# The second four units of a convolution are loaded whole, at the end of the stage before, instead of channel by channel during it

## The edit

The early loads of the second bank (units 4 to 7) are taken out of the loop: six that were issued 8 parts ahead of channel 7, one for channel 6 and one for channel 7 at its end. Units 4 to 7 are loaded by `load_unit`, two transfers of 512 KB each, right after the last early load of the first bank, which waits for the store of channel 7's first tile. The semaphore counts in `unit_loaded` follow.

```diff
+EARLY_LOADED = 4
@@ unit_loaded
-            if u < EARLY_U:
-                return first_loaded[u // (EARLY_U // 2)], 16 * C
-            before = u // UN - (u % UN < EARLY_U)
+            if u < EARLY_LOADED:
+                return first_loaded[0], 16 * C
+            before = u // UN - (u % UN < EARLY_LOADED)
             return yin_loaded[u % UN], 32 * before + 16 * len(windows(u))
@@ block.sync
-            EARLY = {PARTS * (CHUNKS - TILES) - 2 * LEAD + m: (1, m) for m in range(NCH - GROUP_CH)}
-            EARLY |= {PARTS * (CHUNKS - TILES) + m: (0, m) for m in range(NCH - GROUP_CH)}
+            EARLY = {PARTS * (CHUNKS - TILES) + m: (0, m) for m in range(NCH - GROUP_CH)}
             LATE = PARTS * CHUNKS - LEAD
-            EARLY |= {LATE - 2: (0, NCH - 2), LATE - 1: (1, NCH - 2)}
+            EARLY |= {LATE - 2: (0, NCH - 2)}
@@
                     sp.wait_ge(*tile_stored(CHUNKS - TILES))
-                    for bank in range(2):
-                        load_channel(bank, NCH - 1)
+                    load_channel(0, NCH - 1)
+                    for u in range(EARLY_LOADED, EARLY_U):
+                        load_unit(u)
```

## What the kernel has to compute

```python
# x: (8, 8, 1024, 1024) float32, one image per core
x = x + _L0_conv_ref(_gn(x), L0_conv_w)                        # depthwise 13x13
x = x + _L1_conv_ref(_gn(x), L1_conv_weight, L1_conv_bias)     # 3x3, 8 -> 8 channels
return x
```

## The kernel as it stood

| | value |
|---|---|
| time, median of 3 | 599.87 us |
| profiled execution, its time | 605.08 us |
| profiled execution, span of its slowest core (6) | 603.2 us |
| spans of the eight cores | 593.1 to 603.2 us |
| TensorE busy | 527.9 us (88%) |
| VectorE busy | 504.3 us (84%) |
| ScalarE busy | 410.9 us (68%) |
| moved by DMA | 158.32 MB, mean 262 GB/s |
| chain that ended last | PE 36%, DMA 34%, DVE 18% |

### One profiled run, no edit

One profiled execution on the slowest core, in us unless ns is written; L12 is line 12 of the kernel. 1 busy time (PEld: TensorE's weight loads), 2 busy tenths in 40 slices (PEclk: granted clock), 3 DMA queues, 4 the chain that ended last, 5 costly groups with the idle time before them and its releaser, 6 DMA issues.

```text
span 603.2 us, 8078 instructions; the slowest of 8 cores (593.1 to 603.2 us)
## 1 busy us (share of the span) xinstructions
PE 527.9 (88%) x2914; PEld 237.5 (39%) x2914; DVE 504.3 (84%) x584; ACT 410.9 (68%) x453; POOL 130.9 (22%) x69
## 2 busy tenths in 40 slices
PE   0009999999999999999999999489999999998996
PEld 0003343334443434444344443135555555444453
DVE  3779999889999899998889874389888878876894
ACT  0036776787877686877868783399888756767770
POOL 1305234434425243444444310000000000000000
PEclk9999999999999999999999999779999999999999
DMA  8995999999999999985578999999999999999966
GB/s 220 312 260 143 307 269 286 247 267 249 274 223 268 255 251 285 217 225 131 152 176 191 262 241 233 245 290 271 319 335 333 332 329 330 346 334 316 337 223 216
DMA packets 112270, 158.32 MB, mean 262 GB/s; under 512 B 6511, under 2 KB 85231, under 8 KB 112231
## 3 DMA queue, kind: packets, MB, share of 16 engines
q1 hardware_dynamic: 39298, 91.75, 56.0%
q10 hardware_dynamic: 72933, 66.06, 37.5%
HBM read 74.82 MB, written 67.11 MB: 235 GB/s over the span
## 4 chain that ended last, share of the span: by engine, by line
PE 36%; DMA 34%; DVE 18%; SPq 5%; issue 3%; ACT 3%; DVEq 0%; ACTq 0%
PE acc L473 24%; DMA x<-y 13%; PE acc L489 6%; DVE halves L850 6%; DMA mixed<-y 6%; DMA x<-in_xb 5%; DMA y<-yst 4%; DVE xbn L769 3%; PE acc L554 3%; DMA halves_y<-y 3%; DVE yst L863 3%; DMA sides<-halves 3%; SPq L294 2%; DMA mixed<-mixed 2%; SPq L350 2%
## 5 line engine op out<-in xcount | busy, mean ns | idle before, releaser
L473 PE MATMUL acc<-halves,both_weights 128*128 128x512 f16 x1152 | 262.5, 384 | 7.9 <-DVE both_weights L843 5.6
L554 PE MATMUL acc<-x,sign 128*128 128x512 f16 x584 | 177.1, 385 | 13.1 <-ACT x L703 6.6
L473 PEld LDWEIGHTS acc<-halves,both_weights 128*128 128x128 f16 x1152 | 109.0, 98 | 155.9 <-issue 26.9
L850 DVE SCALAR_TENSOR_TENSOR halves<-x,gain,halves 128x1040 f16<-128x1040 f32 x64 | 95.5, 1493 | 16.1 <-ACT halves L601 15.9
L922 DVE TENSOR_TENSOR x<-halves,x 128x2048 f16<-128x2048 f32 (+2 forms) x39 | 83.9, 2153 | 20.6 <-ACT x L682 20.3
L435 POOL TENSOR_TENSOR mixed<-x 128x1040 f32<-128x1040 f32 x32 | 64.6, 2018 | 154.5 <-DVE halves L850 144.5
L863 DVE SCALAR_TENSOR_TENSOR yst<-acc,unscale,halves_y 128x1024 f32<-128x1024 f32 x64 | 81.6, 1277 | 12.8 <-DMA y<-yst 11.7
L769 DVE BATCH_NORM_STATS2 xbn<-x 128x6 f32<-128x508 f32 (+1 forms) x128 | 79.1, 669 | 15.5 <-DMA x<-in_xb 15.2
L618 ACT ACTIVATE square_buf<-yst,unlevel 128x1024 f16<-128x1024 f32 x64 | 72.8, 1137 | 27.5 <-DVE yst L863 27.5
L435 POOL TENSOR_TENSOR x<-x 128x1040 f32<-128x1040 f32 x32 | 65.9, 2060 | 65.0 <-DVE halves L850 56.3
L609 ACT ACTIVATE halves_y<-acc,level,unscale 128x1024 f32<-128x1024 f32 x32 | 38.5, 1203 | 60.4 <-PE acc L491 34.2
(11 more groups left out here) (97 smaller groups left out, 440.0 us busy)
## 6 DMA issues: line engine op xcount, KB each, us to landing
y<-yst ACTq DMA_DIRECT2D x31, 1024.0 KB, 9.6
x<-in_xb SPq DMA_DIRECT2D x56, 520.0 KB, 7.2
y<-yst ACTq DMA_DIRECT2D x21, 896.0 KB, 11.4
x<-y SPq DMA_DIRECT2D x31, 448.0 KB
sides<-halves SPq DMA_DIRECT2D x96, 130.0 KB, 5.7
x<-y SPq DMA_DIRECT2D x18, 512.0 KB, 11.2
y<-spare_out ACTq DMA_DIRECT2D x7, 896.0 KB, 11.8
y<-both_weights ACTq DMA_DIRECT2D x6, 896.0 KB, 10.7
```

Source lines behind the costliest of these rows:

```text
L473: mm = nc.tensor.matmul(sums(part)[:, a:a + 4, :], wt[k % 2][:, w:w + P], part_rows(src[r])[:, a:a + 4, j:j + J_OUT], start=starts and j = ...
L554: mm = nc.tensor.matmul(out, wt, src[:, c0 + tap - 1:c1 + tap - 1, 1:1 + J_OUT], start=first, stop=last)
L850: nc.vector.scalar_tensor_tensor(out=part_rows(lo[m % RING]), in0=part_source(n, part), scalar=gain[g % 2][:], in1=part_rows(hi[m % RING]) ...
```

## Expected

It took backlogged DMA engines at the end of stage 1 and nearly full ones in stage 2 as the bound. 7 us lost against about 4.5 us credit gave 2.5 us slower: 602.4 us, range 594.5 to 607.5 us.

## On the chip

Change in run time: +2.3%.

The changed kernel takes 613.61 us (median of 4 runs, 612.92 to 614.68) against 599.65 us: a ratio of 1.0233, 95% interval 1.0200 to 1.0266. It is slower by 14.0 us. The profiled execution took 612.92 us (605.08 before) with a span of 611.1 us on core 2 (603.2 before), and the eight cores' spans average 607.0 us, where they averaged 598.7. The bytes moved are the same, 158.32 MB. A few executions of the kernels in the experiments fell in a slower state of the chip, in which one die shows a lower granted clock; all medians and ratios here are of the others.

A forecast was written before the change was run, and what follows sets the result against it.

The forecast's parts named there:

- What bounds the kernel there: End of stage 1: DMA backlogged, share 1.08 at 221 GB/s; stage 2: DMA nearly full, 316 to 349 GB/s.
- The start of stage 2, 8 us earlier through a store 10 us shorter: End of stage 1: channel 7's first-tile store some 10 us shorter than 24.30 us, so stage 2 starts some 8 us earlier.
- VectorE's waits for tile stores: Before stage 2: taking six 512 KB transfers out from 320 us on should remove these waits; no separate size given.
- the lead: In stage 2: the 8 us gained at its start is eaten by longer waits for loads later on.
- The first term: From 320 us to the first bank's first loads: about a quarter of 29 us was spare DMA time, 7 us lost.
- The second term: Stage 2 and end of stage 1: about 4.5 us won back from DMA share 0.96 and less crowding.
- The strongest way to the other side: Stage 2 loads paced by buffers and latency, not DMA throughput: about 594 us; faster by over 0.2% had chance 0.34.

The follow-up runs named there:

- the first experiments: The first four follow-up runs, edits of the changed kernel or the kernel before, all on one chip, where the kernel before took 599.83 us.

## Review

### Why the prediction was right in its direction and wrong in its size

**The main cause.** The change made the kernel 14.0 us slower. It takes six loads of 512 KB out of a stretch, 320 to 350 us, in which the DMA engines had room for them, and puts them where the DMA engines are full. The rate of the first stretch fell from 247 to 149 GB/s (mean of the eight cores), 2.95 MB, and from 350 to 560 us it was 311.0 GB/s before and 310.6 GB/s after: nothing was made up. With the four units' loads left out the kernel took 595.6 us, with them early 599.7 us, with them late 613.6 us: the same bytes cost about 4 us in one place and 18 us in the other.

**What bounds the kernel there** (DMA engines full at the end of stage 1 and in stage 2): right over the whole of stage 2. Three orders of the late loads and the last tile's store took much the same: the changed kernel 613.6 us, the store on ScalarE's queue 613.7 us, the store ahead of unit 7's loads 612.4 us. In the last of them VectorE no longer waited for that store at unit 4, and units ran 12 us ahead, until one wait of 13.9 us for a load and the copy behind it gave all of it back. Between 418 and 492 us of the profile before the change the units do follow each other every 5.28 us with TensorE as what they wait for. A reading that was not tested is that the units loaded ahead carry the kernel there, and the backlog of the DMA engines is felt later.

**The start of stage 2, 8 us earlier through a store 10 us shorter:** overestimated. The store of channel 7's first tile took 21.5 us instead of 24.3: the first bank's loads (units 0 to 3) are still issued from 346 us on, and the DMA share is still 1.06 to 1.12 from 350 us on. VectorE's waits for tile stores before stage 2 were to go away and fell from 11.7 to 6.9 us. Stage 2's first split began at 388.4 instead of 393.3 us, 4.9 us earlier, 0.7 us after the statistics were ready where it had been 3.3. That the lead would be eaten later was right.

**The failed steps.** The forecast was a sum of two terms, 7 us lost and 4.5 us won back, so 2.5 us slower. Both terms were mis-sized, and a third cost stood in it at nothing.

**The first term, how much room the moved bytes had had:** too small. The prediction took the DMA share just ahead of the early loads, 0.67 to 0.86, concluded that a quarter of 29 us was spare, 7 us, and called the rest of the 9.5 us that the bytes take backlog. The stretch was also shorter than it was read: the first bank's first load is issued at 346.2 us, not at 349. Without the early loads the share was 0.45, 0.62 and 0.60 in the three stretches of 10 us from 320 us on, so about 13 us were spare. The 2.95 MB had fitted into that, and the full 9.5 us is lost.

**The second term, the credit of 4.5 us** for a DMA share of 0.96 in stage 2 and a less crowded end of stage 1: never came. From 480 to 560 us the share is 0.96 to 0.99 after the change and was 0.96 to 0.98 before, and the bytes moved from 350 to 560 us did not grow, though more were waiting. Here a share of 0.96 was no room. Without this credit and with the room measured the same sum says 9.5 us slower.

**A cost that was not foreseen.** The store of the last tile of stage 1 is issued behind the new loads. It landed after 35.4 instead of 18.9 us, and held unit 4 for 12.9 us; TensorE had worked 4.2 of the 10 us ahead of 430 us and came back at a granted clock of 0.53, its lower level. Another queue does not help: issued from ScalarE's queue, with no load ahead of it there, the store took 40.1 us. Making that store late with all loads in their old place cost 5.8 us (605.6 us). On top of the late loads it costs little: with the store moved up the changed kernel takes 612.4 us, a ratio of 1.0195 (1.0157 to 1.0234) against 1.0233 (1.0200 to 1.0266), within what can be measured. The two costs do not add.

**The strongest way to the other side** (loads paced by buffers and latency, 594 us) did not happen; even with the loads left out the kernel only reached 595.6 us.

**What stays open.** The bytes explain 9.5 of the 14.0 us. The two profiled executions also differ by just 7.8 us in time and 8.3 us in mean span, as the one before (605.08 us) was 5.4 us above its median; over all executions the mean span of the cores is 594.2 us for the kernel before (13 on the chip of the first experiments) and 607.2 us for the changed one (4), 13.0 us apart. An execution of the kernel before with only the last store on ScalarE's queue, which took 599.89 us, moved 316.5 GB/s from 350 to 560 us. Against 310.6 GB/s that is another 1.2 MB, or 4.0 us, so a slightly lower rate under the late loads would fill the gap; but it rests on one profile each, and why the rate should be lower was not tested. The profiles point at the stall: from 400 to 440 us, where it lies, the cores moved 298 GB/s after the change and 295 GB/s with only the last store late, against 332 GB/s in that execution (313 in the profile before the change), at a share of 1.01 to 1.03 in all four. A rival that was not tested either is TensorE's clock: its mean granted value from 350 to 560 us was 0.976 before and 0.956 after, 0.964 with only the last store late and 0.960 with the store moved up. So it is not known how much of the last 4 us belongs to the stall.

### What to carry to other kernels

Before moving a transfer, price the room at both ends: the DMA share of the stretch it leaves, with its own bytes taken out, and the share of the stretch it goes to; bytes that sit in spare time are nearly free however crowded the stretch looks with them in it. Here a start 4.9 us earlier was worth nothing, as the stage behind it is fed by full DMA engines. And when loads are moved, look for an urgent transfer that is issued behind them, on whichever queue, such as a store that frees a buffer.

### What the runs showed of the hardware that was not expected

A DMA instruction can hold its queue for a long time when the DMA engines are behind: one load's issue took 27.8 us on SyncE's queue after the change, and 12.8 us before it, at DMA shares of 1.0 to 1.1. With the last tile's store on ScalarE's queue one store's issue took 10.4 us there, with ScalarE's own work idle for 9.4 us behind it.

A full DMA share is not one rate: in the kernel before, the share was 1.05 from 320 to 350 us at 247 GB/s and 0.98 from 440 to 500 us at 336 GB/s (means of the eight cores). What can be moved in a stretch has to be read from a stretch with the same kind of transfers.
